# Second transposed operand of a 2048-token attention and feed-forward block: transposing transfers on ScalarE's queue in place of TensorE transposes

## The diff under test

The 32 steps keep their slots, their loads and their scaling. The transposes on TensorE and the copies out of bank 7 on ScalarE and VectorE go. In their place ScalarE issues, at the slot of every step, one transposing transfer from the bf16 buffer `xnb` straight into xT (128 x 1024 bf16, 256 KB), as soon as GpSimd has written the buffer. Two semaphores, one for each buffer, tell of landing: GpSimd waits on them before it writes a buffer again, and VectorE before the sums of a half.

```diff
--- before.py
+++ after.py
@@ -315,6 +315,7 @@
     d_pst = [sem(f"d_pst{i}") for i in range(4)]
     d_qs = [sem(f"d_qs{i}") for i in range(4)]
     d_xh = [sem(f"d_xh{i}") for i in range(3)]
+    d_xt = [sem("d_xt0"), sem("d_xt1")]
     d_pb = [sem(f"d_pb{i}") for i in range(3)]
     d_rc, d_rs = sem("d_rc"), sem("d_rs")
     d_q = [sem(f"d_q{i}") for i in range(4)]
@@ -340,7 +341,7 @@
     v_c11, v_c22 = sem("v_c11"), sem("v_c22")
     a_s1, a_s2 = sem("a_s1"), sem("a_s2")
     v_nm, t_nm, a_ln, g_ln, a_w = sem("v_nm"), sem("t_nm"), sem("a_ln"), sem("g_ln"), sem("a_w")
-    g_xn, t_xn, a_x1, v_x1 = sem("g_xn"), sem("t_xn"), sem("a_x1"), sem("v_x1")
+    g_xn = sem("g_xn")
     v_ap, g_rd, v_ar, v_a = sem("v_ap"), sem("g_rd"), sem("v_ar"), sem("v_a")
     v_wo, g_xs, t_y, v_s = sem("v_wo"), sem("g_xs"), sem("t_y"), sem("v_s")
     d_wn = sem("d_wn")
@@ -471,7 +472,8 @@
             if k == 0:
                 e.wait_ge(a_w, 4)
                 e.wait_ge(g_xn, 32)
-                e.wait_ge(t_xn, 32)
+                for b in range(2):
+                    e.wait_ge(d_xt[b], 16 * 16)
                 for b in range(4):
                     e.wait_ge(d_pst[b], 16 * ((NPST + 3 - b) // 4))
             if k >= 3:
@@ -707,7 +709,7 @@
         def scale_xn(step):
             t = step // 2
             if step >= 2:
-                e.wait_ge(t_xn, step - 1)
+                e.wait_ge(d_xt[step % 2], 16 * (step // 2))
             e.wait_ge(d_xh[step % 3], 16 * (step // 3 + 1))
             e.tensor_scalar(xnb[step % 2], x_h[step % 3], nmA[:, t:t + 1], rstdA[:, t:t + 1],
                             ALU.add, ALU.mult).then_inc(g_xn, 1)
@@ -861,8 +863,8 @@
                         e.wait_ge(g_x2, NT)
                         e.wait_ge(v_mv, NT)
                 else:
-                    e.wait_ge(a_x1, 8 * (p + 1))
-                    e.wait_ge(v_x1, 8 * (p + 1))
+                    for b in range(2):
+                        e.wait_ge(d_xt[b], 16 * 8 * (p + 1))
             if n == 0 and which >= 3:
                 e.wait_ge(t_pl, 2 * NPL)
             e.tensor_tensor(dst, x0, x1, op).then_inc(v_b, 1)
@@ -905,12 +907,6 @@
                 e.wait_ge(t_nm, s - 1)
             own(e.tensor_copy(nhi[s % 2], part))
             e.tensor_tensor(nlo[s % 2], part, nhi[s % 2], ALU.subtract).then_inc(v_nm, 1)
-
-        def evac_xn(step):
-            t, hf = step // 2, step % 2
-            e.wait_ge(t_xn, step + 1)
-            e.tensor_copy(xT[t // 8][:, 8 * hf:8 * hf + 8, (t % 8) * 128:(t % 8 + 1) * 128],
-                          psb[7].rearrange("p (k c) -> p k c", k=8)).then_inc(v_x1, 1)
 
         def token_sum(src, col, p, dst):
             return e.scalar_tensor_tensor(dst, src, 1.0, wtok[:, p * 1024:(p + 1) * 1024],
@@ -1029,10 +1025,6 @@
 
         def extra(i, j):
 
-            for b in range(j if j > 1 else 0, j + 1):
-                step = XN_SLOTS.get((i, b))
-                if step is not None and step % 2 == 1:
-                    evac_xn(step)
             if (i, j) in SPLIT_AT:
                 split_norm(SPLIT_AT[(i, j)])
             if j == 2:
@@ -1239,17 +1231,17 @@
                 e.wait_ge(v_x, 2 * 8)
             e.activation(wtok[:, n * 512:(n + 1) * 512], lnb[0], AF.Exp, scale=-0.5).then_inc(a_w, 1)
 
-        def evac_xn(step):
+        def transpose_xn(step):
             t, hf = step // 2, step % 2
-            e.wait_ge(t_xn, step + 1)
-            e.activation(xT[t // 8][:, 8 * hf:8 * hf + 8, (t % 8) * 128:(t % 8 + 1) * 128],
-                         psb[7].rearrange("p (k c) -> p k c", k=8), AF.Copy).then_inc(a_x1, 1)
+            e.wait_ge(g_xn, step + 1)
+            e.dma_start(xT[t // 8][:, 8 * hf:8 * hf + 8, (t % 8) * 128:(t % 8 + 1) * 128],
+                        xnb[step % 2], transpose=True).then_inc(d_xt[step % 2], 16)
 
         def extra(i, low, high):
             for j in range(low, high + 1):
                 step = XN_SLOTS.get((i, j))
-                if step is not None and step % 2 == 0:
-                    evac_xn(step)
+                if step is not None:
+                    transpose_xn(step)
                 s = NORM_AT.get((i, j))
                 if s is not None:
                     log_norm(s)
@@ -1444,27 +1436,11 @@
             e.matmul(ps[7], ones, nhi[s % 2], start=True, stop=False)
             e.matmul(ps[7], ones, nlo[s % 2], start=False, stop=True).then_inc(t_nm, 1)
 
-        def transposes_xn(s):
-            if s == 0:
-                e.wait_ge(a_ln, 8)
-            elif s % 2 == 1:
-                e.wait_ge(a_x1, s // 2 + 1)
-            else:
-                e.wait_ge(v_x1, s // 2)
-            e.wait_ge(g_xn, s + 1)
-            for k in range(8):
-                ins = e.transpose(psb[7][:, k * 128:(k + 1) * 128],
-                                  xnb[s % 2][:, k * 128:(k + 1) * 128], idtb)
-            ins.then_inc(t_xn, 1)
-
         def product(i, j, bank, a, b, first=True, last=True):
             for k in range(8):
                 ins = e.matmul(ps[bank], a[:, k, :], b[:, k, :], start=(first and k == 0), stop=(last and k == 7),
                                skip_group_check=not (first and last))
             ins.then_inc(t_m, 1)
-            step = XN_SLOTS.get((i, j))
-            if step is not None:
-                transposes_xn(step)
             step = NORM_AT.get((i, j))
             if step is not None:
                 norm(step)
```

## The computation

```python
xn = _layernorm(x, axis=-1)
# attention: s
Xn = _layernorm(xn, gamma, beta)
Q, K, V = jnp.split(Xn @ W_in + b_in, 3, axis=-1)        # 2048 x 6144
K, V = _rotary(K, ROT_DIM), _rotary(V, ROT_DIM)
A = 0.5 * jnp.sum(_cos_sim(K) * _cos_sim(V), axis=-2) + 0.5
s = (A[:, None, :] * Q) @ W_out + b_out + xn
# feed-forward: g
gate = _silu(_qlinear(xn, wq_gate, s_gate))              # 2048 -> 5632, W = (wq - 128) * scale
up   = _qlinear(xn, wq_up, s_up)
g = _silu(_qlinear(gate * up, wq_down, s_down))          # 5632 -> 2048
out = x + s * g
```

## Where the time went without the edit

| | before |
|---|---|
| three timed runs | 2627.19, 2763.63, 2876.82 us (median 2763.63) |
| the profiled execution's own time | 2626.71 us |
| its span, slowest core (all cores) | 2625.2 us (2605.4 to 2625.2) |
| granted TensorE clock by core | 0.993 to 0.996 |
| PE busy | 2538.3 us, 97% of the span |
| VectorE, ScalarE, GpSimd busy | 1452.1, 638.2, 523.1 us |
| the chain that ended last | PE 90%, DVE 5%, DMA 2%, issue 2%, ACT 1% |

### Its profile

How to read it: one execution, slowest core, us unless ns; L and a number is a source line. 1 busy time by engine, 2 the same in 40 slices (tenths; PEclk the granted TensorE clock), 3 DMA queues, 4 the chain that set the end, 5 groups by cost and what they waited for, 6 DMA issues and landing times.

```text
span 2625.2 us, 37023 instructions; the slowest of 8 cores (2605.4 to 2625.2 us)
## 1 busy us (share of the span) xinstructions
PE 2538.3 (97%) x12144; PEld 1171.6 (45%) x12144; DVE 1452.1 (55%) x2157; ACT 638.2 (24%) x848; POOL 523.1 (20%) x528
## 2 busy tenths in 40 slices
PE   4899999999899999999999999999989999999999
PEld 3544344445344444444444444444434444444444
DVE  4578777755666766776765556555433332222332
ACT  3432223333342333233333323320000000000000
POOL 4555444313120000332320000002221000000000
PEclk9999999999999999999999999999999999999999
DMA  9716343559673645867758554548997535455522
GB/s 244 145 39 107 62 89 69 107 119 212 150 172 65 128 90 111 155 144 152 146 106 138 102 101 86 100 112 233 244 273 245 203 137 176 165 187 171 174 86 69
DMA packets 144795, 368.51 MB, mean 140 GB/s; under 512 B 16992, under 2 KB 58080, under 8 KB 136160
## 3 DMA queue, kind: packets, MB, share of 16 engines
q0 software_dynamic: 28400, 118.54, 27.9%
q1 hardware_dynamic: 85104, 166.85, 21.5%
q10 hardware_dynamic: 31104, 80.75, 8.7%
HBM read 409.10 MB, written 98.57 MB: 193 GB/s over the span
## 4 chain that ended last, share of the span: by engine, by line
PE 90%; DVE 5%; DMA 2%; issue 2%; ACT 1%; POOL 0%; DVEq 0%; SPq 0%; ACTq 0%; POOLq 0%
PE ps L1462 55%; PE ps L1567 23%; PE ps L1556 7%; PE ps L1429 3%; DMA s_scr<-xs 1%; DVE sumB L868 1%; DVE bnst L783 1%; DMA x_t<-x 1%; PE ps L1456 1%; PE ps L1410 0%; DVE xT L868 0%; DVE hst L1027 0%; DVE wA L895 0%; DVE m L966 0%; DVE wS L882 0%
## 5 line engine op out<-in xcount | busy, mean ns | idle before, releaser
L1567 PE MATMUL ps<-wdB,hT 128*128 128x512 bf16 x2816 | 607.9, 379 | 0.0
L1462 PE MATMUL ps<-xT,wS 128*128 128x512 bf16 x2048 | 485.5, 380 | 8.6 <-ACT m4s L1265 7.5
L1567 PEld LDWEIGHTS ps<-wdB,hT 128*128 128x128 bf16 x2816 | 275.5, 98 | 332.2
L1462 PEld LDWEIGHTS ps<-xT,wS 128*128 128x128 bf16 x2048 | 200.5, 98 | 251.8 <-issue 11.6
L1462 PE MATMUL ps<-xT,wA 128*128 128x512 bf16 x1024 | 244.0, 381 | 13.4 <-DVE m L966 13.4
L1462 PE MATMUL ps<-xT,wB 128*128 128x512 bf16 x1024 | 241.9, 379 | 6.9 <-DVE wS L883 4.2
L1133 DVE TENSOR_TENSOR fst<-ps,sdB 128x512 f32<-128x512 f32 x64 | 44.2, 691 | 369.2 <-PE ps L1567 350.7
L1462 PE MATMUL ps<-sumB,wA 128*128 128x512 bf16 x1024 | 242.7, 380 | 0.0
L1462 PE MATMUL ps<-sumB,wB 128*128 128x512 bf16 x1024 | 241.9, 379 | 0.0
L1462 PE MATMUL ps<-sumB,wS 128*128 128x512 bf16 x1024 | 241.9, 379 | 0.0
L1389 ACT ACTIVATE fst<-fst 128x512 f32<-128x512 f32 x64 | 40.3, 629 | 799.9 <-DVE fst L1133 799.9
(11 more groups left out here) (105 smaller groups left out, 2563.1 us busy)
## 6 DMA issues: line engine op xcount, KB each, us to landing
wdB<-wd_scr ACTq DMA_DIRECT2D x24, 1408.0 KB, 12.6
wA<-wg POOLq DMA_DIRECT2D x49, 512.0 KB, 7.2
wB<-wu POOLq DMA_DIRECT2D x49, 512.0 KB, 10.1
h_scr<-hst ACTq DMA_DIRECT2D x176, 128.0 KB, 3.2
wd_scr<-wd POOLq DMA_DIRECT2D x64, 352.0 KB, 12.4
hT<-h_scr ACTq DMA_DIRECT2D x16, 1408.0 KB, 12.0
x_h<-x SPq DMA_DIRECT2D x32, 512.0 KB, 8.7
x_y<-x SPq DMA_DIRECT2D x64, 256.0 KB, 5.8
```

The source lines that it names most:

```text
L1462: ins = e.matmul(ps[bank], a[:, k, :], b[:, k, :], start=(first and k == 0), stop=(last and k == 7), skip_group_check=not (first and last))
L1567: ins = e.matmul(ps[O_BANKS[t % 8]], hT[il // 4][:, k, il % 4 * 128:(il % 4 + 1) * 128], wdB[SLOT_OF[n]][:, k, :], start=(k == 0), stop=(k ...
```

## Timing with the edit

Run time went up by 2.0%.

| | before | after |
|---|---|---|
| timed runs on one comparison (6 each) | 2622.77 lowest, 2695.41 median | 2671.96 lowest, 2713.72 median |
| ratio of the undisturbed runs | | 1.0205, 95% interval 1.0173 to 1.0238 |
| span of the profiled execution, slowest core | 2625.2 us | 2676.7 us |
| PE busy | 2538.3 us, 97% | 2544.2 us, 95% |
| granted TensorE clock by core | 0.993 to 0.996 | 0.977 to 0.986 |

Some runs of both kernels are disturbed (one die or both at a lower mean clock, down to 0.81), so the medians are not compared. The change makes the kernel slower by 2%: about 54 us on 2627, 51.5 us between the two profiled spans.

What follows compares the result with a forecast made beforehand. TensorE was taken to bound the kernel where the change acts; with DMA work added, +16 us (2643) at plain rate and +55 us (2682) at half, the middle, about +33 on 2627, gave 2660 us, range 2602 to 2800.

Steps and rivals of the forecast that it cites:

- The gain on TensorE: Where the operand is remade, 19.5 us of transposes and three waits of 2.8 us go: at most 22 us, 0.8%, won.
- The load on the DMA engines as the cause: The added transfers fall in the two stretches where the DMA engines are already 0.94 and 0.79 busy.
- The clue that GpSimd already waited 38.2 us for x_h: GpSimd's wait for x_h in the profile before, cited as a sign that the DMA engines are loaded there.
- The size of that load: 4.2 MB added in each stretch take an estimated 19.5 us at 215 GB/s; transposing should run below the plain rate.
- From load to time: Weights and x_h set the pace in both stretches: +16 us at plain rate, +55 at half; middle taken, about +33.
- the route to a clear loss at a quarter of the plain rate: Transfers take 5 us each; ScalarE waits for GpSimd, which waits for landings; stretches 155 and 146 us, about 2760 us.
- The chances: Whole kernel: faster by over 2% 0.02, within 2% 0.53, slower by over 2% 0.45.

## Looking back

### Why the prediction had the direction and the range, and missed the size and its parts

**The main cause.** The transposing transfers put 8.4 MB in 33,792 small packets on the 16 DMA engines, in two stretches in which these were already 0.94 and 0.79 busy with weights, stores and the reload of x. Amid that traffic they land 9.1 us after their issue in the median and up to 22.8 us, and through ScalarE's and SyncE's queues that reaches TensorE, which then also runs at a lower clock. The number that shows it: with the reload of x cut from 512 KB to 4 KB a step and no wait, issue or transfer taken out (the scaling then works on old data), the same kernel is 0.4% slower than before in place of 2.05%; with those loads gone altogether it is level with it (0.9999, 0.9983 to 1.0014).

**The gain on TensorE: right.** 19.5 us of transposes and 2.8 us of waits were to leave the path. They left. All of it was given back. Even with the reload of x gone about 20 us of it were lost, as the kernel was level with before and not 0.8% faster.

**The load on the DMA engines as the cause: right.** The forecast read it from the DMA share of the stretches in the profile before, and the kernels with the reload of x cut or gone confirm it. The clue that GpSimd already waited 38.2 us for x_h did not lead on: that wait fell.

**The size of that load: right in sum, by another way.** At 215 GB/s the 8.4 MB would have taken 39 us, at half of that rate 78, and about the middle was taken; the packets of that queue took 61 us more than before, 138 GB/s. That it fits is in part luck. A packet's time holds waiting: it rose by 61 us on this queue and by 10 us over all queues in the mean of the cores, and when the same transfers were added to the kernel before it was 93 us on this queue. And plain transfers of whole rows, 2 KB a piece, took 24 us in the mean of the cores, in pieces of 256 B 50 us: most of what makes a transposing transfer dear is shared by plain small pieces, not a lower rate of transposing. The Trainium skill, "Advanced Engine Details and Errata", section X-Bar Transpose (TRN2), says that transposing DMAs are as fast as regular ones; that holds here to within 61 against 50 us if the regular one also goes in 256 B pieces, and not against whole rows. The Trainium skill, "DMA: Bandwidth & Descriptors", section Why small descriptors are slow (HBM only), says that transfers from SBUF to SBUF do not suffer from small descriptors; here they do, 50 us against 24 us and a kernel 1.4% slower than before against about 0.5%, and the measurement decides.

**From load to time: wrong.** The forecast added the DMA work of a stretch and let the supply of weights and x_h set the pace, partly absorbed by two buffers and a queue of weights: +33 us net, 2660 us. Measured were +54 us, about 2681 by the ratio. This is the step that failed: the supply did not set the pace. TensorE's waits that name the sums of new weights are 8.9 us from 560 to 900 us, and GpSimd's wait for x_h fell from 38.2 to 12.8 us. The pace was set by landings (9.1 us in the median, up to 22.8) that hold GpSimd; SyncE stands behind GpSimd with the stores of Q, ScalarE behind the stores (78.6 us against 14.9 before), TensorE behind ScalarE's copy of a unit's first product, 39.4 us in nine waits. The forecast had a way near to it, as the route to a clear loss at a quarter of the plain rate: ScalarE in front of its outputs, waiting for GpSimd. It was taken at 64% of the plain rate, and by SyncE's order, which the forecast did not name. The two buffers that appear in it are not its cause: with four buffers the ratio was 1.0212 (1.0132 to 1.0292), as each transfer landed later.

**The clock: missing from the sum.** No term of the forecast stood for it. Behind the waits of 6 and 11 us TensorE's granted clock is 0.61 and 0.50, and from 629 us on it stays near 0.8 for long stretches; on the slowest core the lower clock costs 36 us, as much as the waits themselves (33 us). There the forecast of waiting, 33 us net and the 19.5 us won back, was too high, 53 us against 33, and the total still too low, 53 against 69. On six of the eight cores the lower clock costs about 20 us or less. That the waits bring the lower clock is read from their order in time, and no run shows it. The profile before had the hint: its one long wait, 7.5 us, stood in a window at 0.92.

**The chances.** Within 2% was given 0.53 and slower by over 2% 0.45; the ratio, 1.0205 with an interval of 1.0173 to 1.0238, lies across that bound.

What stays open: how much of the added landing time is queueing for the engines and how much is the memory behind them; the two were not measured apart. The share of ScalarE's issues in the slowdown was seen in the traces and not isolated, and neither was the cause of the 20 us that are given back with the reload of x gone.

### What to carry to other kernels

Before work is moved from TensorE to the DMA engines, read their share in just that stretch and not over the span, and count the added transfers by the size of their pieces (here 8.4 MB took 24 us of packet time in 2 KB pieces and 61 us transposing, in the mean of the cores). Ask then what stands in order behind a late landing, on every queue that issues or waits for it, and look at the longest landing as well as the median. Add a term for the clock behind waits of TensorE of more than a few us: here it cost half as much as the waiting on most cores and as much on the slowest. Two more buffers did not help here, where the DMA engines were behind.

### What the runs showed of the hardware that was not expected

- **The clock after a wait.** TensorE after the change, on core 0, around the wait of 6 us, behind that of 11 us, and later (us, busy PE, PEld, DVE, ACT, POOL, granted clock, DMA share, GB/s):

```profile
615.00:621.00 6.00, 0.08 (x1) 0.00 (x0) 0.00 (x0) 1.21 (x2) 0.00 (x0) 0.69 0.92 178
621.00:625.00 4.00, 3.86 (x12) 1.46 (x13) 3.20 (x5) 0.00 (x0) 1.04 (x1) 0.61 0.93 176
625.00:629.00 4.00, 3.95 (x19) 1.83 (x19) 0.00 (x0) 0.00 (x0) 2.87 (x4) 1.00 0.29 46
...
647.00:651.00 4.00, 3.57 (x8) 1.35 (x10) 3.18 (x5) 0.07 (x1) 0.90 (x1) 0.50 0.94 119
...
740.00:750.00 10.00, 9.91 (x39) 4.15 (x39) 6.15 (x10) 2.42 (x3) 2.37 (x2) 0.81 0.80 188
```

  After the 6 us wait the stretch is granted 0.61, between the levels of 1.2 and 2.4 GHz, and the next one 1.00. Behind the 11 us wait it is 0.50. But later the clock stands at 0.81 for tens of us with TensorE busy 9.91 of 10 us, on core 0; core 5 has 1.00 from 710 to 740 us. From 720 to 740 us core 1 has 0.81 too, and cores 2 and 3 of the same die have 1.00. The Trainium skill, "TensorE: Matmul & The Clock Gate", Part 1, tells of a peak-current limiter that holds a die at 13/16 (0.8125) once three of its cores run dense matmuls. The 0.81 agrees with that figure, but here two cores of the die have it and two do not; the profiled execution of the kernel before does not agree with the condition, as all eight of its cores run dense matmuls at 0.993 to 0.996.
- **The issue of a transposing transfer.** It takes ScalarE 1.23 us at least, a plain one of the same bytes 0.60 us in 256 B pieces and 0.47 us in 2 KB pieces; with the DMA engines behind, one issue took up to 20.4 us, with all that stands behind it in ScalarE's order.
